# In the attention passes the blocks' x is loaded from ScalarE's queue instead of the sync queue

**Profiler page.** One profiled execution on the slowest core, in us unless ns is written; L12 is line 12 of the kernel. 1 busy time (PEld: TensorE's weight loads), 2 busy tenths in 40 slices (PEclk: granted clock), 3 DMA queues, 4 the chain that ended last, 5 costly groups with the idle time before them and its releaser, 6 DMA issues.

```text
span 4281.7 us, 68010 instructions
## 1 busy us (share of the span) xinstructions
PE 4070.6 (95%) x27296; PEld 3736.1 (87%) x27296; DVE 2072.9 (48%) x3220; ACT 1090.8 (25%) x1731; POOL 777.7 (18%) x588
## 2 busy tenths in 40 slices
PE   8999999999999999999999999999999999995999
PEld 6888888988898888888889898888988888895999
DVE  2256444664447533474445743466444754447333
ACT  2254111531116211251113411153111621125000
POOL 0035000530007100170003600044000620007000
PEclk9999999999999999999999999999999999997555
DMA  5535899659996599856997589965899659982674
GB/s 185 154 104 186 249 275 273 222 164 277 266 278 213 162 274 274 262 182 203 277 274 221 173 249 276 281 213 173 260 279 274 223 152 282 271 265 99 195 230 164
DMA packets 1002371, 966.99 MB, mean 226 GB/s; under 512 B 55760, under 2 KB 820560, under 8 KB 1002064
## 3 DMA queue, kind: packets, MB, share of 16 engines
q1 hardware_dynamic: 1002064, 962.66, 75.3%
HBM read 632.92 MB, written 329.52 MB: 225 GB/s over the span
## 4 chain that ended last, share of the span: by engine, by line
PE 72%; DMA 13%; DVE 6%; SPq 4%; ACT 2%; issue 2%; POOL 1%; POOLq 0%; DVEq 0%; ACTq 0%
PE ps L370 30%; PE ps L434 27%; DMA x_in<-x_dram 12%; PE ps L378 7%; PE ps L395 3%; PE ps L402 3%; SPq L261 2%; ACT x_hi L480 2%; DVE x_lo L587 2%; DVE e_col L638 1%; DVE e_col L646 1%; SPq L264 1%; DVE sums L658 1%; DVE sums L655 1%; PE ps L424 1%
## 5 line engine op out<-in xcount | busy, mean ns | idle before, releaser
L370 PE MATMUL ps<-w_hi,x_hi 128*128 128x512 f32 x1824 | 760.1, 417 | 15.2 <-DVE x_lo L587 15.2
L595 DVE COPY v_out<-ps 128x512 f32<-128x512 f32 x288 | 198.9, 691 | 1111.1 <-PE ps L370 1111.1
L370 PE MATMUL ps<-w_lo,x_hi 128*128 128x512 f32 x1824 | 736.6, 404 | 0.0
L370 PE MATMUL ps<-w_hi,x_lo 128*128 128x512 f32 x1824 | 735.8, 403 | 0.0
L658 DVE SCALAR_TENSOR_TENSOR sums<-ps,gamma_bv,sums 128x384 f32<-128x384 f32 x768 | 453.1, 614 | 328.0 <-PE ps L434 325.0
L434 PE MATMUL ps<-e_row,ring_a 96*128 96x96 f32 x4096 | 550.6, 300 | 43.9 <-DVE sums L658 36.3
L434 PEld LDWEIGHTS ps<-e_row,ring_a 96*128 96x128 f32 x4096 | 538.9, 216 | 48.7 <-issue 48.4
L655 DVE TENSOR_TENSOR sums<-ps,sums 128x384 f32<-128x384 f32 x768 | 409.8, 555 | 341.7 <-PE ps L434 338.7
L489 ACT ACTIVATE v_out<-ps 128x512 f32<-128x512 f32 x288 | 171.4, 595 | 1483.2 <-PE ps L370 1483.0
L434 PE MATMUL ps<-e_col,ring_a 96*128 96x96 f32 x4096 | 530.2, 294 | 11.3 <-DVE sums L658 8.9
L434 PEld LDWEIGHTS ps<-e_col,ring_a 96*128 96x128 f32 x4096 | 522.7, 211 | 13.2 <-issue 13.1
(11 more groups left out here) (68 smaller groups left out, 5449.5 us busy)
## 6 DMA issues: line engine op xcount, KB each, us to landing
ring_a<-values SPq DMA_DIRECT2D x1024, 192.0 KB, 4.5
values<-v_out SPq DMA_DIRECT2D x576, 256.0 KB, 3.7
sums<-x_dram SPq DMA_DIRECT2D x384, 384.0 KB, 5.9
out_dram<-sums SPq DMA_DIRECT2D x384, 384.0 KB, 4.3
x_in<-x_dram SPq DMA_DIRECT2D x228, 512.0 KB, 6.7
ring_b<-values SPq DMA_DIRECT2D x512, 192.0 KB, 4.7
ring_a<-x_dram SPq DMA_DIRECT2D x60, 512.0 KB, 5.3
keys_queries<-kq_out SPq DMA_DIRECT2D x210, 128.0 KB, 3.7
```

The costliest lines, as they stand in the source:

```text
L370: mm = nc.tensor.matmul(ps[:, V_BANK + t, 0:C], v[p][:, k, at], w[:, k, :], start=(i == 0), stop=(i == 3 * KT - 1))
L595: nc.vector.tensor_copy(v_out[1][:, :], ps[:, V_BANK + 1, 0:C]).then_inc(v_kept[1], 1)
```

**Starting point.**

- median of three runs: 4258.83 us (4252.74 to 4310.52)
- the profiled execution: 4283.95 us, span 4281.7 us
- TensorE matmul busy: 4070.6 us (95%), mean granted clock 0.929
- VectorE busy: 2072.9 us (48%)
- ScalarE busy: 1090.8 us (25%)
- GpSimd busy: 777.7 us (18%)
- DMA: 966.99 MB, mean 226 GB/s, hardware queue 75.3% of 16 engines' span
- on the chain that ended last: PE 72%, DMA 13%, DVE 6%, sync queue 4%, ACT 2%

**Computes.**

```python
def reference(x, Wq, bq, Wk, bk, Wv, bv, gamma):      # x (8, 512, 96, 96)
    q = einsum('oc,bchw->bohw', Wq, x) + bq            # 64 channels
    k = einsum('oc,bchw->bohw', Wk, x) + bk            # 64 channels
    v = einsum('oc,bchw->bohw', Wv, x) + bv            # 512 channels
    e_h = einsum('bchw,bcgw->bhwg', q, k)              # diagonal masked with -inf
    e_w = einsum('bchw,bchv->bhwv', q, k)
    attn = softmax(concatenate([e_h, e_w], -1), -1)
    out_h = einsum('bcgw,bhwg->bchw', v, attn[..., :96])
    out_w = einsum('bchv,bhwv->bchw', v, attn[..., 96:])
    return gamma * (out_h + out_w) + x
```

**Change tried.** The function that issues the load of x takes the engine as an argument and moves out of the sync engine's program. The first two loads, the loads of the first image and those of each image's blocks 1 to 12 stay on the sync queue. In the passes the sync engine issues none; ScalarE does, in its part of each block from block 12 of an image on, behind the conversion of this block's x_hi and ahead of its wait for this block's values. The waits of the load itself are the same: that this block's x_hi and x_lo are written, so that the single buffer is free.

```diff
@@ -200,26 +200,27 @@
             b, i = divmod(n, NB)
             return max(b - 1, 0) * HELD + (min(i + 1, HELD) if b else 0)
 
+
+        def load_x(eng, n):
+            b, i = divmod(n, NB)
+            eng.wait_ge(x_hi_done, had[n] + 1)
+            eng.wait_ge(x_lo_done, had[n] + 1)
+            if i == 1 and b:
+
+                eng.wait_ge(att_mm, (b - 1) * UNITS)
+            eng.dma_start(x_in[slot(n)],
+                         x[b].rearrange("(t p) h w -> p t (h w)", p=P)[:, :, i * BP:(i + 1) * BP]
+                         ).then_inc(x_loaded[slot(n)], 16)
+
         block_ = ctx.enter_context(nc.Block())
 
         @block_.sync
         def _(sp):
-            def load_x(n):
-                b, i = divmod(n, NB)
-                sp.wait_ge(x_hi_done, had[n] + 1)
-                sp.wait_ge(x_lo_done, had[n] + 1)
-                if i == 1 and b:
-
-                    sp.wait_ge(att_mm, (b - 1) * UNITS)
-                sp.dma_start(x_in[slot(n)],
-                             x[b].rearrange("(t p) h w -> p t (h w)", p=P)[:, :, i * BP:(i + 1) * BP]
-                             ).then_inc(x_loaded[slot(n)], 16)
-
             def load_next_x(n):
 
                 behind = has_next[n]
                 if behind is not None and (behind < NB or behind % NB != 1):
-                    load_x(behind)
+                    load_x(sp, behind)
 
             def store_values(n):
                 b, i = divmod(n, NB)
@@ -277,8 +278,8 @@
             sp.dma_start(bv[:, :], bv_d).then_inc(params_in, 16)
             sp.dma_start(ident[:, :], ident_d).then_inc(params_in, 16)
             sp.dma_start(diag[:, :], diag_d).then_inc(params_in, 16)
-            load_x(0)
-            load_x(1)
+            load_x(sp, 0)
+            load_x(sp, 1)
             for n in range(NB):
                 load_next_x(n)
                 store_values(n)
@@ -299,7 +300,7 @@
                         store_kq(next_n + i)
 
                 if more:
-                    load_x(next_n + 1)
+                    load_x(sp, next_n + 1)
                 if b:
 
                     for r in range(NY):
@@ -326,9 +327,6 @@
                 for k in range(UNITS):
                     ct, u = divmod(k, 2 * NU)
                     rows, u = divmod(u, NU)
-                    if more:
-                        for i in blocks_before(k):
-                            load_next_x(next_n + i)
                     if k + AHEAD < UNITS:
                         load_values(first + k + AHEAD)
                     r, rest = divmod(u, YR // R)
@@ -484,6 +482,8 @@
                 more = n + 1 < B * NB
                 if more and slot(n + 1) != slot(n):
                     split(n + 1)
+                if b and i >= PASS_FIRST and has_next[n] is not None:
+                    load_x(act, has_next[n])
                 act.wait_ge(v_mm[0], n + 1)
                 act.wait_ge(v_stored[0], n * 16)
                 nc.scalar.activation(v_out[0][:, :], ps[:, V_BANK, 0:C], ACT.Copy).then_inc(v_kept[0], 1)
```

**Effect.** Change in run time: -3.5%.

The changed kernel took 4098.47 us in the median of four runs (4096.12 to 4100.07), the kernel before 4262.04 us beside it. The ratio is 0.9647 with a 95% interval of 0.9604 to 0.9691, so it is 3.5% faster. I had forecast 4195 us, with 4135 as the lower bound: the direction was right, the size far too small. The profiled execution of the kernel before took 4283.95 us, 22 more than its median, so the two traces differ by more (183.9 us of span) than the medians do (163.6).

A forecast was written before the change was run, and what follows sets the result against it. TensorE was taken to bound the kernel. Of the 98 us that transfers allowed as an upper bound, about two thirds, 64 us, was expected back: 4259 - 64 = 4195 us, with a range of 4135 to 4265.

The forecast's parts named there:

- late loads held TensorE up through VectorE's order: In the passes ScalarE waits for x 40.2 us, VectorE for ScalarE 27.7 us, then TensorE waits for VectorE.
- the load would leave about 5 us earlier, take about 7 us, and then nearly always be in time: The x load is issued about six units (5 us) earlier; loads land in 7.3 us median, 11.1 at most.
- what the transfers would allow: Per pass, about 97 MB at 281 GB/s take 347 us against 361: at most 14 us back, 98 in all.
- The loss per pass: Each of seven passes loses near 40 us, a step taking 15.7 us, about 1.65 us too much.
- the loads of values would suffer and the kernel be slower, 4310 us: x loads take turns from the ring's loads: 0.3 us on each of 168 steps, 4310 us; over 2% slower, chance 0.05.
- The slow restart: After waiting for VectorE, TensorE restarts slowly: the block behind such a wait took 7.8 us, a free one 5.5.

**Why the prediction was right in direction and wrong in size.**

**The main cause** is that the loads of x are issued earlier, so that x is there before VectorE comes to split it. In the kernel before, the load of the next block's x left 1.7 us after a block had started and landed 9.1 us behind that start, where ScalarE could have used it at 7.6. VectorE stood still in its program, waiting for x_hi, for 186.3 us after the first image; TensorE ran out of empty attention banks, waited 84.4 us for them, and came back at the lower clock. After the change the load leaves 3.3 us ahead of the block and lands 3.9 us behind its start, VectorE waits 5.2 us and TensorE not at all for such a bank. The stretch up to the last x_lo, which holds the seven passes with blocks beside them, is 182.5 us shorter: 83.5 us less idle time of TensorE, and 99.0 us less busy time for the same matmuls, at a mean granted clock of 0.99 where it was 0.97.

With the load on the sync queue, but issued 1.2 us ahead of the block, the kernel took 4099.77 us against the changed kernel's 4098.47. With the load on ScalarE's queue behind the condition under which the sync engine issued it before, it left 0.7 us ahead of the block, since it no longer stood behind the sync engine's other issues, and the stretch was 103.8 us shorter than before. With the load on ScalarE's queue but issued inside the block the kernel took 4383.64 us, 2.2% more than the kernel before. So the time of issue decides, and the second queue helps only by letting the load leave sooner.

**That late loads held TensorE up through VectorE's order: right.** (The load that I read on the chain as one of 6 to 9 us took 9.13 and 9.19 us in its two rows.) With the code of the loads unchanged, and VectorE's split put four units later, TensorE's waits for a bank went from 84.4 us to none, the kernel took 4180.49 us, 0.9754 of before, and its stretch to the last x_lo 98.7 us less. The missing part has a cost of its own: x_lo was then only just ready for its block, and a step without a late load took 14.36 us where a free one takes 14.06.

**That the load would leave about 5 us earlier, take about 7 us, and then nearly always be in time: right.** It moved from 1.7 us behind to 3.3 us ahead of the block, took 7.0 us in the median, and ScalarE's wait for it went from 269.4 us to 0.9. What I did not see is that the sync engine ran behind its own program: the load was written one unit ahead of the block and issued after its start. Six issues, 3.5 us, stood ahead of one such load on the chain.

**The term that failed: what the transfers would allow. At 281 GB/s a pass of 97 MB would take 347 us against 361, which gives back at most 14 us a pass, 98 in all; I forecast two thirds of that, with no row for the share.** The seven passes gave 182.5/7 = 26.1 us each in the traces (23.4 by the medians). Two things were wrong in the term. The first is its sum: the bytes are those of 24 steps, but 361 us lie between 24 conversions and are 23 steps. From the first unit to the last, the same pass took 369.5 us before and 337.7 after, and moved 96 MB in both. With these the same rate allows 369.5 - 342 = 28 us in that pass, twice as much, and 165 us over the seven, which took 365.1 us in the mean. The second is the ceiling: 281 GB/s was the rate at which the kernel before asked in a stretch with late loads in it, with transfer engines busy for 95% of the time, and not the most they move. The changed kernel moves 284 GB/s over a whole pass, and two dense stretches show more (stretch, its length, busy time of PE, PEld, DVE, ACT and POOL, granted clock, DMA share, GB/s):

```profile
1520.00:1566.00 46.00, 46.00 (x319) 42.38 (x317) 18.55 (x30) 6.65 (x10) 0.00 (x0) 1.00 1.01 327
1600.00:1650.00 50.00, 50.00 (x351) 46.24 (x351) 21.56 (x36) 6.65 (x10) 0.00 (x0) 1.00 1.04 325
```

327 and 325 GB/s with TensorE never idle. The trace of before had the hint: over 15.06 us around one free step it moved 303 GB/s.

```profile
1190.00:1205.06 15.06, 15.06 (x110) 14.10 (x110) 6.82 (x12) 2.13 (x3) 0.00 (x0) 1.00 0.95 303
```

The price of the fuller transfer engines is there, but has slack: a load of a unit's values lands after 5.8 us in place of 4.5, is issued up to eleven units ahead, and TensorE doesn't wait for one.

**The loss per pass, which I put near 40 us, was itself too high**, and the bound from the transfers hid that. The pass I took it from lost 33 us: the 24 conversions there spanned 361.1 us before and 328.0 after (1381.1 to 1709.1, the last start being one step of 14.06 ahead of 1723.2). The first step of a pass is longer than the others in both kernels, by 4.6 us in the changed one (328.0 - 23 x 14.06), and I had counted it as a loss. The average pass lost 26. The two terms err in opposite directions: with 40 us back in each of seven passes and no bound the forecast would have been 4259 - 280 = 3979 us, 119 too low. The direction came from the mechanism; the size came from the wrong bound.

**That the loads of values would suffer and the kernel be slower, 4310 us: didn't happen.** They land later, as said, and TensorE waits for none.

**The slow restart was named, and priced only within the loss per pass.** Of the 184 us of span, 100 are less busy time for the same matmuls. TensorE's granted clock over a pass was 0.95 and is 1.00. Behind a wait of 2.5 us for a bank a block of 24 products took 7.8 us where a free one takes 5.5: in its first 3.8 us the granted clock was 0.50 (1.2 GHz), with a product every 0.43 us, and in its last 2 us it was 1.00 (2.4 GHz), with one every 0.23 us. The Trainium skill, "TensorE: Matmul & The Clock Gate", Part 1, says that the clock is halved or full and that idling brings the half rate; the trace of this block agrees, and its time lies between the two rates because the clock changed within it.

The Trainium skill, "DMA: Bandwidth & Descriptors", section "Issuing engines are not separate DMA queues", says that transfers from several engines share the same 16 DMA engines and that spreading them saves only the issuing sequencer's time. The runs agree: on ScalarE's queue, behind the same condition, x took 7.7 us and no less than before, and what it saved was the sync engine's delay, 2.4 us a load.

VectorE's wait is not the size of the loss. From the kernel before to the load issued inside the block VectorE's wait for x_hi grows by 53 us and the last x_lo comes 135 us later. TensorE's own waits for a bank account for it: they grow by 62.7 us (84.4 to 147.1), its idle time up to the last x_lo by as much, and its busy time by 72.3 us, at a granted clock of 0.95 in place of 0.97. So here, as in the gain of the change (83.5 and 99.0 us), a microsecond of TensorE's idle time went with about 1.2 us of longer matmuls. That profiled execution was 33 us above its kernel's median, so its 135 us are at the high end.

**What to carry to other kernels.**

A load's place in a program is not its time of issue: where one engine issues every transfer, measure how long after the event it should precede it really leaves, and where its consumer stands. Give a single-buffered load all the slack that its buffer's last reader allows, and note which in-order engine would stand still for it, since what it blocks there is what counts (here the emptying of banks: 84.4 us of TensorE's waiting went with 182.5 us in all). Don't read a ceiling for transfers off a stretch in which something else was late; look for the fastest stretch first, and divide bytes and time of the same number of steps.

**What the runs showed of the hardware that I had not expected.**

- The 16 DMA engines moved 325 to 327 GB/s in stretches of 46 and 50 us, at a busy share of 1.01 to 1.04. In the kernel before the same share of 0.95 had gone with 281 and with 303 GB/s, so here the share did not tell the room that was left.
- A DMA issue isn't always short. On the sync queue the issue of x took 0.37 to 3.77 us, 0.51 in the median, in the kernel that issued it early there, and 0.37 to 0.45 on ScalarE's queue in the changed kernel. No run shows why.
- The attention of the last image, the same work in every kernel, took 458 us at a granted clock of 0.59 in some executions and 411 us at 0.67 in others. With the load early on the sync queue, six runs of one kernel took 4055.64 and 4060.13, at a mean granted clock of 0.961, or 4098.8 to 4106.0 us, at 0.948 to 0.949. That is 1.1%, more than many a change is worth. No run shows what sets it.
